# Block transposes on VectorE for routed rows, and a new order of work in expert 0, in an attention and mixture-of-experts layer

## The edit

Chunks 1 to 6: the routed rows are no longer turned by TensorE and copied by ScalarE. Sixteen DMAs move blocks of 32 partitions inside SBUF, from `packed` to `swap` (which takes the place of `h2`), and one VectorE transpose of 32 by 32 blocks makes `h2T` from them at step 13. That puts the columns in another order, so the gate weights are loaded a second time in that order (`gate_cols`, `gate_rows`), with eight small DMAs and four VectorE operations at the start. Logits move from step 12 to 14, choice from 13 to 15, counts from 15 to 16, slots from 16 to 17, and the sends from steps 16 to 19 to steps 17, 18 and 19 (two tiles in the last).

Expert 0: VectorE turns part 1 ahead of the choice of the last 256 tokens, and part 2 ahead of the split of expert 1's weights; the modulation of the last tokens comes two hidden tiles earlier, and the counts come after the third up product, not the first. The row loads of a part are ordered by choice, each choice with a semaphore of its own, so the transpose of the first choice waits for that alone.

```diff
@@ -161,6 +161,8 @@
             modcol = sb("modcol", [P, 4, B], F32)
             gwT = sb("gwT", [P, GROUPS, E], F32)
             gate16 = sb("gate16", [P, GROUPS, 2, E], F16)
+            gate_cols = sb("gate_cols", [P, KD, E], F32)
+            gate_rows = sb("gate_rows", [P, GROUPS, 2, E], F16)
             gbB = sb("gbB", [P, E], F32)
             expert_no = sb("expert_no", [P, E], F32)
             choice_base = sb("choice_base", [P, TILES, K], F32)
@@ -196,6 +198,7 @@
             attn32 = attn[:].rearrange("p a b c -> p (a b c)").bitcast(F32)
             stage = [probT_split[:].rearrange("p a b m q -> p (a b m q)"), q[:, 4:8, :].rearrange("p a b -> p (a b)"),
                      attn32[:, 0:2048], attn32[:, 2048:4096]]
+            swap = h2[:].rearrange("p t d -> p (t d)").bitcast(F16).rearrange("p (t b n) -> p t b n", t=TILES, b=GROUPS)
             wmod = v[:, 1:4, :].rearrange("p a b -> p (a b)").rearrange("p (k n) -> p k n", k=KD)
             mod_rows = h2[:, 0:2, :]
             MOD_ROW_OPS = 6
@@ -278,7 +281,8 @@
                 return c if c == LAST and name in LATE_NAMES else c - 1
 
             ROUTE_AT = {"stats": 4, "rstd": 5, "norm": 6, "scale": 6, "shift": 7, "token": 8, "pack": 9, "low": 9,
-                        "turn": 11, "logits": 12, "softmax": 13, "exp": 13, "top": 13, "counts": 15, "slots": 16, "send": 16}
+                        "swap": 10, "turn": 13, "logits": 14, "softmax": 15, "exp": 15, "top": 15, "counts": 16, "slots": 17, "send": 17}
+            TILES_SENT_AT = {17: [0], 18: [1], 19: [2, 3]}
             LAST_AT = {"stats": 4, "rstd": 5, "norm": 5, "scale": 6, "shift": 7, "token": 7, "pack": 8, "low": 8,
                        "turn": 9, "logits": 10, "softmax": 10, "exp": 11, "top": 11, "counts": 12, "slots": 12, "send": 13}
 
@@ -296,7 +300,7 @@
                     names += [n for n in projections_at(c, i) if c == LAST]
                     if c > 0:
                         at = route_at(c)
-                        names += (route_groups[0:2] if i == at["turn"] else []) + (route_groups[2:3] if i == at["logits"] else []) \
+                        names += (route_groups[0:2] if c == LAST and i == at["turn"] else []) + (route_groups[2:3] if i == at["logits"] else []) \
                             + (route_groups[3:4] if i == at["counts"] else [])
                     if c == LAST and i == OUT_AT:
                         names += [("out", 0)]
@@ -338,8 +342,8 @@
             x2_ready, r_stat, r_mv, r_var, r_rstd, r_xn, r_scaled, r_h2, r_pack_hi, r_pack = (
                 sem(n) for n in ("x2_ready", "r_stat", "r_mv", "r_var", "r_rstd", "r_xn", "r_scaled",
                                  "r_h2", "r_pack_hi", "r_pack"))
-            r_soft, r_exp, r_count, r_lift, r_send, sent = (
-                sem(n) for n in ("r_soft", "r_exp", "r_count", "r_lift", "r_send", "sent"))
+            r_soft, r_exp, r_count, r_lift, r_send, sent, swapped, turned = (
+                sem(n) for n in ("r_soft", "r_exp", "r_count", "r_lift", "r_send", "sent", "swapped", "turned"))
             def batch(c):
                 return c // CPB
 
@@ -394,6 +398,11 @@
                     for g in range(GROUPS):
                         sp.dma_start(gwT[a * HALF:(a + 1) * HALF, g, :], gate_w[:, g * HALF:(g + 1) * HALF].rearrange("e p -> p e"),
                                      allow_slow_non_contiguous=True).then_inc(gate_loaded, 16)
+                for g in range(GROUPS):
+                    for kd in range(KD):
+                        at = g * HALF + kd * 32
+                        sp.dma_start(gate_cols[32 * g:32 * g + 32, kd, :], gate_w[:, at:at + 32].rearrange("e p -> p e"),
+                                     allow_slow_non_contiguous=True).then_inc(gate_loaded, 16)
                 sp.dma_start(gbB[:], gate_b.partition_broadcast(P)).then_inc(gate_loaded, 16)
                 sp.wait_ge(mod_row, MOD_ROW_OPS)
                 sp.dma_start(mod_dram[:, 0:2, :], mod_rows[0:B]).then_inc(mod_stored, 16)
@@ -461,11 +470,17 @@
                                          ALU.mult, ALU.subtract).then_inc(split_lo, 1)
 
             def gate_weights(dve):
-                dve.wait_ge(gate_loaded, 16 * (2 * GROUPS + 1))
+                dve.wait_ge(gate_loaded, 16 * (2 * GROUPS + KD * GROUPS + 1))
                 dve.tensor_scalar(gate16[:, :, 0, :], gwT[:], W_SCALE, None, ALU.mult).then_inc(sil, 1)
                 dve.wait_ge(sil, 5)
                 dve.scalar_tensor_tensor(gate16[0:HALF, :, 1, :], gwT[0:HALF], W_SCALE, gate16[0:HALF, :, 0, :], ALU.mult, ALU.subtract)
                 dve.memset(gate16[HALF:, :, 1, :], 0.0)
+                for a in range(2):
+                    op = dve.tensor_scalar(gate_rows[:, 2 * a:2 * a + 2, 0, :], gate_cols[:], W_SCALE, None, ALU.mult)
+                op.then_inc(sil, 1)
+                dve.wait_ge(sil, 6)
+                dve.scalar_tensor_tensor(gate_rows[:, 0:2, 1, :], gate_cols[:], W_SCALE, gate_rows[:, 0:2, 0, :], ALU.mult, ALU.subtract)
+                dve.memset(gate_rows[:, 2:4, 1, :], 0.0)
 
             def mod_gates(dve):
                 gates, made, step, minus = pv[:, 0:D], mod_rows[:, 0, :], gated[:, 0, :], gated[:, 1, :]
@@ -526,6 +541,13 @@
                             return
                         sp.wait_ge(x2_ready, 2 * (c + 1))
                         sp.dma_start(xt[c], x[:, c * TILES:(c + 1) * TILES, :]).then_inc(x2_sent, 16)
+                        r = c + 1
+                        if r < LAST:
+                            sp.wait_ge(r_pack, r)
+                            for g in range(GROUPS):
+                                for b in range(GROUPS):
+                                    sp.dma_start(swap[32 * g:32 * g + 32, :, b].bitcast(U16),
+                                                 packed[32 * b:32 * b + 32, :, g * P:(g + 1) * P].bitcast(U16)).then_inc(swapped, 16)
 
                 def attention_tensor(pe):
                     def claim(c, name):
@@ -683,7 +705,9 @@
 
                     def route_logits(r):
                         c, t0, nt, rows_out = route_round(r)
-                        if r < NC:
+                        if r < LAST:
+                            pe.wait_ge(turned, r)
+                        elif r < NC:
                             for kd in range(KD):
                                 bank, before = group(r, ("h2T", kd))
                                 pe.wait_ge(gen_free[bank], before + 1)
@@ -695,7 +719,7 @@
                         for s in range(nt):
                             for g in range(GROUPS):
                                 mm = pe.matmul(dst[:, s * 2 * E:(s + 1) * 2 * E], blocks[:, g, (t0 + s) * P:(t0 + s + 1) * P],
-                                               gate16[:, g].rearrange("p b e -> p (b e)"), start=(g == 0), stop=(g == GROUPS - 1))
+                                               (gate_rows if r < LAST else gate16)[:, g].rearrange("p b e -> p (b e)"), start=(g == 0), stop=(g == GROUPS - 1))
                         mm.then_inc(full, 1)
 
                     def route_counts(r):
@@ -729,7 +753,7 @@
                             if last:
                                 for name in projections_at(c, i):
                                     project(c, name)
-                            if not first and i == at["turn"]:
+                            if last and i == at["turn"]:
                                 route_transposes(c)
                             if not first and i == at["logits"]:
                                 route_logits(c)
@@ -777,7 +801,7 @@
                         pe.wait_ge(rows_turned, 2)
                         for ft in range(FT):
                             up_product(pe, 0, 0, 1, ft)
-                            if ft == 0:
+                            if ft == 2:
                                 route_counts(NC + 1)
                         for g in range(1, 3):
                             down_product(pe, 0, 0, g)
@@ -943,8 +967,6 @@
                                 ln_modulate(c, c + 2, "lnT")
                             if not last:
                                 copy_probT(c, i - 2)
-                                if not first and i == at["turn"]:
-                                    route_h2T(c)
                                 for name in projections_at(c, i):
                                     evacuate(c, name)
 
@@ -1202,6 +1224,10 @@
                         for i in STEPS:
                             if i >= 6 and i % 2 == 0 and not last:
                                 attn_low(c, (i - 6) // 2)
+                            if not first and not last and i == at["turn"]:
+                                dve.wait_ge(swapped, 16 * GROUPS * GROUPS * c)
+                                dve.transpose(h2T[:].rearrange("p a k (b r) -> p (a k) b r", r=32),
+                                              swap.rearrange("p t b (m c) -> p m (t b) c", c=32)).then_inc(turned, 1)
```

(31 more changed lines are left out.)

## The program it belongs to

```python
h = layernorm(x) * (1 + ca) + sa                     # x: 2 x 2048 tokens, 256 wide
x = x + ga * attention(h)                            # 16 heads of 64, causal window of 128
h = layernorm(x) * (1 + cb) + sb
# mixture of experts: E = 8, FF = 1024, each token goes to its best K = 2, CAP = 640 slots an expert for each choice
logits = h @ gate_w.T + gate_b
probs = softmax(logits); topk_prob, topk_idx = top_k(probs, 2)
for c in range(2):                                   # c-th choice
    pos = running count of earlier tokens with the same c-th choice
    keep = pos < CAP
    slot = topk_idx[:, c] * CAP + pos                # dropped where not keep
    xbuf = rows of h put at their slots
    yb = relu(xbuf @ W1 + b1) @ W2 + b2              # for each expert
    y += yb[slot] * topk_prob[:, c] * keep
x = x + gb * y
```

## The kernel as it stood

| | before |
|---|---|
| median of 3 runs | 1161.39 us (1160.99 to 1162.61) |
| the profiled execution, its own time | 1163.25 us |
| its span | 1161.5 us |
| TensorE (PE) busy | 1096.3 us, 94% |
| VectorE (DVE) busy | 810.4 us, 70% |
| ScalarE (ACT) busy | 679.4 us, 58% |
| GpSimd (POOL) busy | 512.2 us, 44% |
| share of PE in the chain that ended last | 77% |

### One profiled run, no edit

The page is one execution under the profiler, slowest core; times in us unless marked ns, Lnnn a source line. Parts: engine busy times, 40 slices in busy tenths (PEclk is TensorE's granted clock), DMA queues, the critical chain, the costliest instruction groups (busy, mean ns, idle before and its releaser), DMA issues.

```text
span 1161.5 us, 25513 instructions
## 1 busy us (share of the span) xinstructions
PE 1096.3 (94%) x9548; PEld 719.8 (62%) x9548; DVE 810.4 (70%) x1735; ACT 679.4 (58%) x1892; POOL 512.2 (44%) x555
## 2 busy tenths in 40 slices
PE   7999999999999999999998897789999999999996
PEld 4455655655655655655656566455867768585865
DVE  6776586586587586586575777677877778687753
ACT  5676476476477476476475763537374654637361
POOL 2242264364265265265245565334344352524342
PEclk9999999999999999999999999889999999999998
DMA  9743000000000001000300015444345272634000
GB/s 333 142 166 112 19 1 24 33 2 29 29 1 29 29 1 37 20 2 32 92 1 33 19 41 124 103 116 72 98 97 141 57 163 75 156 105 82 23 19 9
DMA packets 109715, 77.46 MB, mean 67 GB/s; under 512 B 72842, under 2 KB 100634, under 8 KB 109340
## 3 DMA queue, kind: packets, MB, share of 16 engines
q1 hardware_dynamic: 98844, 54.32, 19.1%
q0 software_dynamic: 10752, 21.54, 6.2%
HBM read 49.99 MB, written 33.78 MB: 72 GB/s over the span
## 4 chain that ended last, share of the span: by engine, by line
PE 77%; issue 6%; POOL 6%; ACT 5%; DVE 5%; DMA 0%; SPq 0%; ACTq 0%; DVEq 0%; POOLq 0%
PE up L1579 18%; PE down L1594 17%; PE gen L560 11%; PE gen L651 6%; PE gen L574 6%; PE score L597 5%; PE pv L628 5%; PE pt L608 4%; PE pv L635 3%; ACT prob L860 2%; POOL probT_split L1353 1%; POOL probT_split L1355 1%; POOL h L366 1%; PE gen L659 1%; ACT probT L868 1%
## 5 line engine op out<-in xcount | busy, mean ns | idle before, releaser
L1620 ACT ACTIVATE hid<-up,b1T 128x512 f16<-128x512 f32 (+1 forms) x192 | 120.6, 628 | 187.7 <-PE up L1579 175.4
L1579 PE MATMUL up<-xT,w 128*128 128x512 f16 (+1 forms) x1152 | 214.7, 348 | 12.0 <-DVE xT L1488 10.4
L1353 POOL TENSOR_SCALAR_AFFINE_SELECT probT_split<-probT 128x512 f32<-128x512 f32 x128 | 101.4, 793 | 260.8 <-ACT probT L868 256.7
L1594 PE MATMUL down<-w,hid 128*128 128x256 f16 x1920 | 213.1, 273 | 1.1 <-issue 0.8
L1594 PEld LDWEIGHTS down<-w,hid 128*128 128x128 f16 x1920 | 187.5, 98 | 25.9 <-issue 1.3
L560 PE MATMUL gen<-hT,big 128*128 128x512 f16 x768 | 185.5, 381 | 7.4 <-ACT h2T L894 4.3
L860 ACT ACTIVATE prob<-score,negmax 128x128 f32<-128x128 f32 x512 | 180.7, 373 | 0.7 <-DVE negmax L1043 0.7
L1579 PEld LDWEIGHTS up<-xT,w 128*128 128x128 f16 x1152 | 113.2, 99 | 108.2 <-DVE xT L1488 10.7
L1681 POOL DMA_INDIRECT out<-y,tail x80 | 87.5, 1094 | 196.6 <-DVE y L1666 183.7
L1636 DVE TENSOR_TENSOR hid<-hid 128x512 f16<-128x512 f32 (+1 forms) x192 | 113.5, 604 | 78.3 <-ACT hid L1621 53.3
L868 ACT ACTIVATE probT<-pt 128x512 f32<-128x512 f32 x128 | 76.8, 600 | 95.8 <-PE pt L608 94.7
(11 more groups left out here) (156 smaller groups left out, 1544.6 us busy)
## 6 DMA issues: line engine op xcount, KB each, us to landing
slot_inputs<-empty_row SPq DMA_DIRECT2D x80, 129.5 KB, 2.6
raw<-slot_inputs SPq DMA_DIRECT2D x28, 320.0 KB
big<-in_L_ffn_W SPq DMA_DIRECT2D x28, 256.0 KB
big<-in_L_ffn_W SPq DMA_DIRECT2D x7, 1024.0 KB
out<-x SPq DMA_DIRECT2D x7, 512.0 KB
x<-in_L_attn_x SPq DMA_DIRECT2D x1, 3072.0 KB, 23.5
kept<-out,tail POOLq DMA_INDIRECT x80
out<-y,tail POOLq DMA_INDIRECT x80
```

Of the source, the lines that this page charges most:

```text
L1353: pool.affine_select(out=probT_split[:, h % 2, :, 1], in_=probT[:, h % 2], pattern=[[0, TILES], [1, P]], compare_op=ALU.is_ge, fill=zero, ...
L1579: mm = pe.matmul(bank, w1[:, par, kd, a, ft * P:(ft + 1) * P], part_rows(e, n, xT[:, par, b * KD + kd, :]), start=(i == 0), stop=(i == 5))
L1594: mm = pe.matmul(down[n][:, s, :], hid[:, ft, a, t * P:(t + 1) * P], w2[:, par, ft, b, :], start=(i == 0), stop=(i == 3 * FT - 1))
L1620: act.activation(part_rows(e, n, hid[:, ft, 0, :]), bank, ACT.Relu, scale=1 / W_SCALE, bias=bias).then_inc(hid_hi, 1)
```

## Timing with the edit

The edit hardly moved the run time (-0.23%).

The kernel after takes 1160.16 us (median of 12 runs) against 1162.85 us before (12 runs): a ratio of 0.9977, 95% interval 0.9967 to 0.9988. It is faster by about 2.7 us, where 18 us were forecast. The profiled span went from 1161.5 to 1158.7 us.

The account below looks back on a forecast made before the run. TensorE was taken to bound the kernel in both the chunks and expert 0. From 1161.4 us, 12 us for expert 0 and 6 us for chunks 1 to 6 came off, giving 1143.4 us, range 1136 to 1154.

Parts of the forecast that it names:

- the term for the chunks: Chunks 1 to 6: 9.8 us gained on TensorE, less 3.6 us charged to VectorE, leaving 6 us.
- sixteen transposes and the wait behind ScalarE's copies: Chunks 1 to 6, TensorE: transposes about 0.92 us a chunk, 5.5 us in all, plus 4.3 us of waits: 9.8 us.
- The charge: Chunks 1 to 6: VectorE's transpose, about 2.36 us, mostly fits in idle time; 0.6 us a chunk charged, 3.6 us.
- Expert 0: Stops of 10.4 us and slow products behind them come back, 14.5 us, less 2.5 us: 12 us gained.
- the transpose of the second part of rows: Expert 0: VectorE's 2.36 us transpose, put in 2.62 us idle before the logits, done with them if rows have come.
- the products behind the stop: Expert 0: products behind both stops return to 0.22 us each, so another 1.4 + 2.7 us may come back.
- the transpose of the third part: Expert 0: VectorE's second transpose stands behind a weight split and two finishing passes, and is moved ahead of both.
- The 2.5 us that the forecast took off for the hidden rows of the third part: Expert 0: these hidden rows still follow VectorE's delayed split, so 2.5 us come off the 14.5 us gain.
- the extra gate loads: The prediction said the extra gate loads nothing, and charged no time for it.

## Review

### Why the forecast was wrong: the choice was moved to a step where TensorE could not cover it

**The main cause.** The change brings 9 to 10 us in expert 0, and loses about half of it again in chunks 1 to 6, where it was to gain as well, by moving the choice of experts from step 13 to step 15. VectorE has one order of work, and its 2.15 us of choice stand right ahead of the low fp16 half of the attention result (`attn`) that TensorE's product of attention weights and values (`pv`) in the next step needs. The Trainium skill says the same of the queue, "ScalarE/VectorE/GpSimdE queues are strict FIFO" (PSUM — Partial Sum Buffer, Engine vs sequencer instructions), and the trace agrees: in chunk 2 `attn` began at 277.44 us, when the last operation of the choice (`onehot`) ended. Step 13 had a query or key projection and a value projection on TensorE, 5.01 us in all, and the choice there left a wait of 0.5 us in step 14. Step 15 has one projection and takes 3.7 us in chunks 1 to 5, so TensorE reaches the `pv` product of step 16 sooner and waits 1.8 to 1.9 us in chunks 1 to 5 and 3.0 us in chunk 6: step 16 went from 4.67 to 7.22 us on average, of which 0.34 us are counts that left step 15. In chunk 6 TensorE's granted clock (the share of its full clock that it was given) also fell in this wait, to 0.70 over step 16; with a value projection moved in earlier chunks the wait in chunk 6 was as long, the clock stayed at 1.00, and that chunk took 1.2 us less. Over the six chunks TensorE's wait for that low half grew from 4.9 to 14.4 us. With the logits, choice, counts, slots and sends at their later steps, but TensorE's transposes kept, the kernel took 1177.0 us against 1163.3 us; with the choice put one step later in the changed kernel it took 1151.21 us; with a value projection of TensorE moved beside the choice, 1150.99 us, against 1160.16 us for the change as it was made.

**The step that failed** is the term for the chunks, which took 9.8 us as gained, charged 3.6 us of it to VectorE's transpose, and left 6 us. The gain was sized well where it arises: sixteen transposes and the wait behind ScalarE's copies were put at 1.6 us a chunk, and step 11 became 1.78 us shorter. The charge was put on the wrong thing. The forecast charged 0.6 us a chunk to the transpose in step 13, and that step kept its length of 5.01 us, although VectorE waited there 2.5 us for the block moves and then turned for 2.3 us; the transpose showed mainly in step 14, which took 0.27 us more than with the same logits and no transpose on VectorE, 1.6 us in all. It charged nothing to the later logits, choice, counts and sends, as if work moved to another step of the same loop were free. Moved alone, that work cost 12.3 us in the six chunks, about 3 us of it by a lower granted clock behind the wait in two of them. With the whole change the chunks lost 4.7 us in the profiled runs.

**A smaller return of the gain.** Step 12 became 0.29 us longer although the logits, about 0.4 us, had left it. In chunks 1 to 5 the `pv` product there waited 0.7 to 1.1 us for GpSimd's masks, 3.8 us in all, which stand behind a low half of the normalised rows that GpSimd makes in step 11, 2.13 us long in chunk 2. Chunk 6 makes none, and its step 12 fell from 5.41 to 5.01 us, as it should with the logits gone. The shorter step 11 no longer covers GpSimd: with the logits moved out of step 12 but TensorE's transposes left in step 11, step 12 took 4.99 us and that wait was not there.

**Why the chunks gain only 3 us even when most of the wait is gone.** In the changed kernel with the choice one step later chunks 1 to 6 took 500.4 us, with the value projection moved beside the choice 499.7 us, against 503.4 us before: 2.9 and 3.6 us, not 6 us. Beside step 12, the first of these kernels gives back time in the last three steps of a chunk, 27.41 against 26.26 us, and the second still waits in step 16 (4.64 us in chunks 1 to 5, where a step with one projection and the counts took 4.06 us before the change).

**Expert 0** was forecast to gain 12 us and gained 9.2 us; with its part of the change run alone the whole kernel took 9.6 us less (0.85%, interval 0.62% to 1.08%). The mechanism held: TensorE's waits for turned rows went from 10.4 to 0.7 us. Two terms were off. The forecast let the transpose of the second part of rows be done when the logits are, if the rows had come; VectorE waited 2.2 us for them, TensorE 0.71 us behind that, and the products behind the stop ran slowly again, 18 in 5.67 us, where the run of expert 0 alone had 18 in 4.06 us after a wait of 0.25 us. And within the down products of the second part TensorE stood for 2.7 us in five pauses, where the kernel before had two of 0.8 us together. They belong to the new order: the four profiled kernels that have it lost 2.4 to 3.2 us there, the two with the old order 0.8 and 0.3 us. The first of them, 0.2 us, ends 0.06 us after the finishing pass of VectorE for which the program lets that product wait; for the others the profile gives no cause, none was tried, and it stays open. The forecast also had the transpose of the third part moved ahead of a weight split and two finishing passes; one of the passes still stands ahead of it. The 2.5 us that the forecast took off for the hidden rows of the third part were not lost there: from the first up product of that part to that of expert 1 the time fell by 1.9 us, where the forecast left 0.2 us.

**The head** (all that runs before chunk 1) **and chunk 7** cost 0.78 and 0.91 us more in the profiled run. In chunk 7, TensorE's granted clock was 0.55 from 710 to 713 us, after a wait of 2.3 us; before, the same products ran at 1.00 after a wait of the same length. Among six profiled kernels chunk 7 took 75.1 to 75.3 us in the three in which the clock fell there, the one with the new order of expert 0 alone among them, and 73.6 to 74.2 us in the three in which it did not, two of them variants of the changed kernel; so in these runs the 0.91 us go with the clock and not with the change. That the extra gate loads cost the 0.78 us was not tried: among six profiled runs the first score product came at 23.6 to 25.2 us in the three kernels with these loads and at 22.4 to 23.0 us in the three without.

### What to carry to other kernels

Where each engine has one fixed order of work, ask for every operation that is moved which operation now stands right behind it on its engine, who waits for that one, and how long that engine has other work. Two steps of a loop that look alike can differ by 1.3 us in the work that covers a delay, so measure the length of each step, not the mean busy time: TensorE was 94% busy before and after. And when a change has two parts in different stages, run each alone: a result near zero hid here a gain of 9 us in one stage and a loss of 5 us in another.

### What the runs showed of the hardware

TensorE ran at its lower clock again after short stops, and not always. After 1.12 and 0.71 us of idle time in the changed kernel it was granted 0.53 of its clock over the next 3 us, the lower of its two levels for most of that time. With the order of expert 0 alone, after 1.12 and 0.25 us at the same place, it was granted the full clock, and with the choice one step later 18 products ran in 4.06 us there after a wait of 0.66 us. So the length of the last stop did not decide it by itself. The clearest pair stands in one run, the one with the later steps and TensorE's transposes kept: in step 16 of chunks 1 and 2 TensorE waited 1.80 us at the same place, with the same work before and behind it; in chunk 1 its granted clock was then 0.50 from 193.79 to 197.21 us, and the step took 8.75 us; in chunk 2 the clock stayed at 1.00, and the step took 7.23 us. Two windows in expert 0, first of the changed kernel, then of the one with the order of expert 0 alone (stretch, its length, busy time and instructions of PE, PEld, DVE, ACT and POOL, granted clock, DMA share, GB/s):

```profile
734.00:737.00 3.00, 2.73 (x7) 1.04 (x8) 2.41 (x18) 0.22 (x1) 0.00 (x0) 0.53 0.74 309
```

```profile
727.80:730.00 2.20, 2.13 (x10) 0.99 (x11) 1.68 (x14) 0.84 (x3) 0.00 (x0) 1.00 0.78 317
```

A block move inside SBUF of 32 KB took SyncE 0.6 us to issue and 1.9 us from issue to landing, against 0.45 us to issue a row load from HBM in expert 0; sixteen of them, issued one after the other, take 10.3 us until the last has been issued, about as long as two steps of the loop.
